# Eight tiles of x requested at once and transposes one product ahead, in an attention and mixture-of-experts kernel

## The diff under test

All eight tiles of x have a buffer and a semaphore of their own and are requested at the start, behind one another on the same queue. `XT` of tile t+1 stands ahead of the product of tile t, and `LN` runs three tiles ahead. Statistics of tiles 4 and 5 come ahead of the first transpose; those of 6 and 7, and one Newton chain for tiles 4 to 7, come behind the first product. The second half of the value weights is requested behind x tile 5 instead of 3; `wqk` still behind tile 7.

```diff
-    o = [("LS", 0), ("LS", 1), ("NW", 0, 2), ("LN", 0), ("LN", 1), ("LS", 2), ("LS", 3), ("NW", 2, 2)]
+    o = [("LS", 0), ("LS", 1), ("NW", 0, 2), ("LN", 0), ("LN", 1), ("LS", 2), ("LS", 3), ("NW", 2, 2),
+         ("LS", 4), ("LS", 5), ("XT", 0), ("LN", 2)]
     for t in range(8):
-        if t in (2, 4):
-            o += [("LS", t + 2), ("LS", t + 3), ("NW", t + 2, 2)]
-        o.append(("XT", t))
-        if t + 2 < 8:
-            o.append(("LN", t + 2))
+        if t + 1 < 8:
+            o.append(("XT", t + 1))
+        if t + 3 < 8:
+            o.append(("LN", t + 3))
         o.append(("V", t, 0))
+        if t == 0:
+            o += [("LS", 6), ("LS", 7), ("NW", 4, 4)]
...
-    xs = [sb(f"xs{i}", [128, D], F32, XSO[i]) for i in range(4)]
+    XSO += [OTH + 27 * KB + 512, OTH + 31 * KB + 512, 120 * KB, 124 * KB]
+    xs = [sb(f"xs{i}", [128, D], F32, XSO[i]) for i in range(8)]
...
-                s.wait_ge(s_st, ti // 2 * 2 + 2 if ti < 8 else ti // 4 * 4 + 4)
+                s.wait_ge(s_st, 2 if ti < 2 else 4 if ti < 4 else ti // 4 * 4 + 4)
...
         q.dma_start(out=bvb[:], in_=bv_in[None, :].partition_broadcast(128)).then_inc(d_bvb, 16)
+        for ti in range(4, 8):
+            load_x(ti)
         for it in ORDER:
             n = it[0]
             if n == "LN":
                 ti = it[1]
                 q.wait_ge(s_ln, ti + 1)
-                if ti < 4:
-                    load_x(ti + 4)
...
-        g.wait_ge(d_x[3], 16)
+        g.wait_ge(d_x[5], 16)
         g.dma_start(out=wv[1][:], in_=wv_in[128:256, :]).then_inc(d_wv[1], 16)
-        g.wait_ge(d_x[3], 32)
+        g.wait_ge(d_x[7], 16)
         for p in range(NP):
             g.dma_start(out=wqk[p][:], in_=wqk_in[p * 128:(p + 1) * 128, :]).then_inc(d_qk[p], 16)
```

More of the change, by code:

```diff
@@ L274, in build_program @@
     d_bvb = sem("d_bvb")
-    d_x = [sem(f"d_x{i}") for i in range(4)]
+    d_x = [sem(f"d_x{i}") for i in range(8)]
     d_xne = sem("d_xne")
@@ L340, in ocount, with xslot, xcount @@
         return sum(1 for i in range(t + 1) if oslot(i) == oslot(t))
+    def xslot(t):
+        return t if t < 8 else t % 4
+    def xcount(t):
+        return 1 if t < 8 else t // 4
     def xnrow(t):
@@ L622, in dve_program @@
                 ti = it[1]
-                v.wait_ge(d_x[ti % 4], 16 * (ti // 4 + 1))
+                v.wait_ge(d_x[xslot(ti)], 16 * xcount(ti))
                 for h in range(2):
-                    v.bn_stats(st6[:, h * 6:(h + 1) * 6], xs[ti % 4][:, h * 512:(h + 1) * 512])
+                    v.bn_stats(st6[:, h * 6:(h + 1) * 6], xs[xslot(ti)][:, h * 512:(h + 1) * 512])
                 v.drain()
@@ L940, in act_program @@
                     s.wait_ge(d_xn[ti % 2], 16 * ((ti - 8) // 2))
-                s.activation(out=xnrow(ti)[:], in_=xs[ti % 4][:], func=AF.Identity, bias=nb_[:, ti:ti + 1],
+                s.activation(out=xnrow(ti)[:], in_=xs[xslot(ti)][:], func=AF.Identity, bias=nb_[:, ti:ti + 1],
                              scale=rs[:, ti:ti + 1]).then_inc(s_ln, 1)
@@ L1019, in load_x @@
         def load_x(ti):
-            q.dma_start(out=xs[ti % 4][:], in_=x_in[ti * 128:(ti + 1) * 128, :]).then_inc(d_x[ti % 4], 16)
+            q.dma_start(out=xs[xslot(ti)][:], in_=x_in[ti * 128:(ti + 1) * 128, :]).then_inc(d_x[xslot(ti)], 16)
         def load_xT(j):
```

## The program it belongs to

```
xn  = layernorm(x)                            # x: 8 x 2048 x 1024, one sequence a core
q, k, v = split(xn @ w_qkv.T + b_qkv)         # 16 heads of 64
att = softmax(q k.T / 8) v                    # local: windows of 256, 128 more keys on each side
a   = att @ w_proj.T + b_proj
top_v, top_i = top_k(xn @ gate_w.T + gate_b, 2)           # 8 experts
f   = sum over the two of softmax(top_v) * ((silu(xn w1 + b1) * (xn w0 + b0)) w2 + b2)
out = x + a + f
```

## Baseline

| what | value |
|---|---|
| median of 3 runs | 1497.63 us (1492.52 to 1501.34) |
| the profiled execution's own time | 1498.32 us |
| its span on the slowest core (core 4) | 1496.6 us |
| spans of the eight cores | 1468.1 to 1496.6 us |
| busy share of the span | PE 86%, DVE 58%, ACT 31%, POOL 31% |
| chain that ended last, by engine | PE 57%, DMA 26%, issue 6%, DVE 4% |

### Profiler output for the unedited kernel

One profiled execution on the slowest core, in us unless ns is written; L12 is line 12 of the kernel. 1 busy time (PEld: TensorE's weight loads), 2 busy tenths in 40 slices (PEclk: granted clock), 3 DMA queues, 4 the chain that ended last, 5 costly groups with the idle time before them and its releaser, 6 DMA issues.

```text
span 1496.6 us, 26835 instructions; the slowest of 8 cores (1468.1 to 1496.6 us)
## 1 busy us (share of the span) xinstructions
PE 1280.3 (86%) x7375; PEld 620.0 (41%) x7514; DVE 861.4 (58%) x3549; ACT 463.3 (31%) x624; POOL 470.3 (31%) x442
## 2 busy tenths in 40 slices
PE   3698789999588688987987998987997999799996
PEld 1344344444343243443443443443443444344442
DVE  4325567786376555654654654654654665356662
ACT  2223334543363132321322322322322232133332
POOL 0100000000000244543543544543544454355551
PEclk9899999999799899998998999998999999899998
DMA  8925702210684776779789786779589587983221
GB/s 215 189 65 165 173 1 69 74 58 15 167 189 131 134 120 109 133 135 175 142 141 165 141 152 107 134 129 170 88 147 148 93 147 123 175 147 66 36 30 29
DMA packets 71399, 180.62 MB, mean 121 GB/s; under 512 B 46615, under 2 KB 46743, under 8 KB 63712
## 3 DMA queue, kind: packets, MB, share of 16 engines
q0 software_dynamic: 60464, 139.92, 54.8%
q1 hardware_dynamic: 10800, 38.98, 7.8%
HBM read 1513.05 MB, written 33.03 MB: 1033 GB/s over the span
## 4 chain that ended last, share of the span: by engine, by line
PE 57%; DMA 26%; issue 6%; DVE 4%; POOL 2%; ACT 2%; DVEq 2%; SPq 0%; ACTq 0%; POOLq 0%
PE ps L544 24%; DMA wex<-wa,idx_d 12%; PE psav L522 12%; DMA sb<-wb,idx_s 9%; PE psg L387 6%; PE psg L371 4%; PE psg L439 3%; POOL wex L1096 2%; DMA ob<-x 1%; PE ps L465 1%; PE psav L488 1%; PE psg L531 1%; DMA out<-ob 1%; PE psav L493 1%; ACT exp L969 1%
## 5 line engine op out<-in xcount | busy, mean ns | idle before, releaser
L544 PE MATMUL ps<-wex,xTb 128*128 (+1 forms) x2443 | 580.2, 390 | 63.9 <-DMA wex<-wa,idx_d 52.1
L544 PEld LDWEIGHTS ps<-wex,xTb 128*128 128x128 bf16 x2496 | 249.6, 100 | 375.6 <-issue 97.8
L1096 POOL DMA_INDIRECT wex<-wa,idx_d x228 | 245.3, 1076 | 306.6 <-PE ps L544 258.8
L522 PE MATMUL psav<-sb,acT 128*128 128x512 bf16 x1210 | 298.4, 389 | 45.0 <-DMA sb<-wb,idx_s 36.5
L918 DVE TENSOR_TENSOR t<-ps,brow 128x512 f32<-128x512 f32 x156 | 107.9, 692 | 382.9 <-PE ps L544 382.2
L1005 ACT ACTIVATE sil<-t 128x512 bf16<-128x512 f32 x156 | 98.3, 630 | 624.3 <-DVE t L918 624.3
L905 DVE STREAM_SHUFFLE brow<-cb 128x128 f32<-128x128 f32 x1248 | 271.3, 295 | 0.0
L522 PEld LDWEIGHTS psav<-sb,acT 128*128 128x128 bf16 x1248 | 116.6, 99 | 160.8 <-issue 53.6
L969 ACT ACTIVATE exp<-ps,c_shift 128x1024 bf16<-128x1024 f32 (+1 forms) x128 | 128.6, 1056 | 123.1 <-PE ps L465 122.3
L929 DVE TENSOR_TENSOR act<-t,sil 128x512 bf16<-128x512 f32 x156 | 108.1, 693 | 34.6 <-issue 34.2
L387 PE MATMUL psg<-xnT,wqk 128*128 128x512 bf16 x490 | 114.3, 383 | 10.6 <-DVE lraw L674 8.7
(11 more groups left out here) (158 smaller groups left out, 853.2 us busy)
## 6 DMA issues: line engine op xcount, KB each, us to landing
xs<-x SPq DMA_DIRECT2D x16, 512.0 KB, 6.7
xTc<-xTc SPq DMA_DIRECT2D x8, 1024.0 KB, 6.9
ob<-x SPq DMA_DIRECT2D x16, 512.0 KB, 5.2
out<-ob SPq DMA_DIRECT2D x16, 512.0 KB, 3.7
wex<-wa POOLq DMA_DIRECT2D x4, 2048.0 KB, 21.6
xn_scratch<-xnr SPq DMA_DIRECT2D x16, 256.0 KB, 7.2
wqk<-wqk POOLq DMA_DIRECT2D x8, 512.0 KB, 19.3
sb<-wb POOLq DMA_DIRECT2D x2, 2048.0 KB, 28.4
```

The costliest lines, as they stand in the source:

```text
L522: m = t.matmul(psav[h][:], acT[s % 2][:, j * 128:(j + 1) * 128], rhs, start=nn == 0 and j == 0, stop=nn == 3 and j == 3)
L544: m = t.matmul(dst, xTb[b % 2][:, k * 128:(k + 1) * 128], rhs, start=k == 0, stop=k == 7)
L1096: g.indirect_dma_start(out=out, out_offset=None, in_=table[:], in_offset=bass.IndirectOffsetOnAxis(ap=idx[:, b:b + 1], axis=0), bounds_che ...
```

## Measured

The kernel now needs 0.6% less time.

The changed kernel takes 1487.59 us (median of 6 runs, 1485.39 to 1489.16) against 1496.74 for the kernel before (median of 6, 1492.52 to 1501.34): 9.15 us less, a ratio of 0.994 with a 95% interval of 0.9919 to 0.9962. In some executions, of every kernel, the cores of one die or of both are granted a lower clock and the time is some per cent longer; the ratios in this document leave those out. The profiled execution took 1487.58 us, with a span of 1486.0 us on its slowest core, core 2.

What follows compares the result with a forecast made beforehand. The prediction took TensorE's waiting in the first 80 us, mostly two layer-norm round trips, as the loss; the gate sum 13 us earlier gives 1497.6 - 13 = about 1485 us, range 1477 to 1493.

Steps and rivals of the forecast that it cites:

- two round trips become one: First 80 us, layer norm: one of two round trips goes; statistics of tiles 6, 7 and a four-tile Newton chain stay, about 6.1 us.
- the 5.55 us: TensorE's idle before the product at 40.58, counted with idling around statistics and a Newton chain filling 43.88 to 50.54.
- the late start: First value product: four more x tiles run beside wv[0], so it starts at 24.6 instead of 21.89 us.
- the pace behind the round trip: Value products from tile 2, starting near 36: 2.5 us a tile brings the gate sum to about 50 or 51 us.
- a product with its transposes needs about 2.5 us warm: Value products on TensorE: at this pace eight need some 20 us, not 42.
- each 1.26 us: Each plain tile's wait for its own transpose's eviction: turning one tile ahead removes most of these steps.
- everything behind shifts along: All behind the front is ordered by semaphores, so the 13 us should reach the end.
- the 13 us: Gain counted at the gate sum, from 64 to about 50 or 51 us, taken whole off 1497.6.
- the weights do not hold the query and key products (QK): QK starts near 66 instead of 79.67, needs its last weight near 90; that weight cannot land much before 70.
- The slow case of the prediction: x tiles and requests ahead delay value weights and wqk until QK stalls: about 1503 us; slower overall was given 0.04.

## Afterwards

### Why the prediction was right, and where it was off

**The cause.** The prediction was 1485 us, within 1477 to 1493; measured were 1487.59. The first 64 us were bound by waiting, not by TensorE's work, and the change shortens the waiting. The kernel became 9.15 us faster (1496.74 to 1487.59) because the gate sum behind the eight first-half value products starts at 51.9 us instead of 63.3 on the mean of the cores. On the slowest core of each kernel the stretch from the first product to the gate sum shrank from 42.1 us (21.89 to 63.99) to 28.5 (23.56 to 52.09). Of these 13.6 us, 9.7 are waits of the value products within the stretch (16.7 us for turned tiles before, 7.0 for evictions after). The other 3.9, an estimate from the starts of the products and transposes, are 3.3 of fewer of them at half pace (7.4 us were lost that way before and 4.1 after) and 0.6 of one transpose that now runs ahead of the first product. Against them stands 1.7 us of a later start, so 11.9 are left.

**The parts of the change need each other for this gate sum.** Its mean start is 63.3 us before and 51.9 changed. Asking for x early with the order left alone makes it 65.5, which is worse. The new order with four x buffers, requested as before, makes it 57.0, because VectorE then waits 9.16 us for x tile 4 ahead of the first eviction; in that kernel the second half of the value weights is also requested ahead of this tile, so the 57.0 do not tell the early requests for x from the later one for the weights. With x early and transposes one tile ahead, but two Newton chains, it is 56.7; with one chain, but no transpose ahead, 56.5 and 57.3. So leaving out one of these three (the new requests, one chain, one tile ahead) gives back 4.6 to 5.7 us at this point. The end times agree with that only roughly: their ratios to before are 1.0011 with early x alone, 0.9969 with the order alone, 0.9937 with two chains, 0.9952 without the transposes ahead and 0.994 with all of it, each with an interval 0.004 to 0.008 wide, so they tell the first of these from the full change and not the others.

**Right: two round trips become one.** The prediction took the idle around each pair of statistics and Newton chain, two round trips through the layer norm, as the main loss and forecast that one remains. One remains: VectorE is taken from 27.74 to 33.87 us, 6.1 us as forecast, and TensorE's product behind it waits 4.35 us. With two chains there were two such gaps of 4.34 us. How a chain reached TensorE in the kernel before is seen in these rows (L361 are the transposes, here of tile 3, L941 ScalarE's layer norm, L949 its eviction of a turned tile):

```profile
34.42 0.61 PE L361 MATMUL psg<-id_bf,xnr 128*128 128x128 bf16 x8
...
37.91 1.24 ACT L941 ACTIVATE xnr<-xs,nb,rs 128x1024 bf16<-128x1024 f32 x1 [5.36 <-DVE nb L649]
...
39.05 1.00 ACT L949 ACTIVATE xnT<-psg 128x1024 bf16<-128x1024 bf16 x1
...
52.98 3.57 PE L371 MATMUL psg<-wv,xnT 128*128 128x512 bf16 x8 [4.84 <-ACT xnT L949]
```

Tile 3 was turned by 35.0 us, but ScalarE, which follows the same list, had the layer norm of tile 4 ahead of its eviction and waited 5.36 us for the chain. In the changed kernel, with the tiles turned one ahead, ScalarE is off the path; VectorE's own eviction still stands behind the chain, and so a gap of 4.35 us is left of 5.55. The prediction also set the 5.55 us beside the chain of 43.88 to 50.54; they belong to the chain of tiles 4 and 5 before it, and the later one is followed by the 4.84 us.

**Right, a little too pessimistic: the late start.** The prediction expected the early x traffic to delay the first product to 24.6 us; it came at 23.56 (23.8 on the mean, 2.4 later than before, and 23.9 with x requested early and the order left alone). The value weights share the transfer engines with more of x: the first half took 12.1 us from request to landing before and 14.2 after (9.54 to 21.65 and 9.16 to 23.32). The Trainium skill states that transfers of all issuing engines run on the same 16 DMA engines and interleave (DMA: Bandwidth & Descriptors, Issuing engines are not separate DMA queues). The trace agrees: the weights that GpSimd requested took 2.1 us longer beside the plain requests for more of x.

**Off: the pace behind the round trip.** From the product of tile 2 to the gate sum the prediction reckoned six tiles at 2.5 us, 15 us, the product and its transposes back to back, and so put the gate sum at 50 or 51 us. The six took 17.3 us (34.76 to 52.09), and the gate sum came near the forecast at 52.09 only because that product began at 34.76 instead of 36: the two errors partly cancel. The step that failed is "a product with its transposes needs about 2.5 us warm". Warm they need 2.3 without a wait, but two things were left out. First, behind the 4.35 us gap TensorE was not warm: the product of tile 2, the transposes behind it and the product of tile 3 took 3.37, 1.06 and 2.16 us, where 1.72, 0.61 and 1.72 are usual later: 2.5 us more. The granted clock from 30 to 40 us was 0.67. Second, the evictions: products waited 0.20, 0.61, 0.60 and 0.60 us, 2.0 in all. The two accumulator banks are handed out in turn, and transposes and products alternate, so every product here gets the same bank and waits for VectorE to empty it (0.69 us an eviction), although the next transposes are already in the other. Before, the wait of 1.26 us for the tile's own eviction covered this, so turning ahead took away about half of each 1.26 us and not most of it. The last two tiles have no transposes behind them, which gives some of this back.

**Off: that everything behind shifts along.** The prediction let the 13 us that it counted at the gate sum reach the end whole. The mean gain was 11.4 us at the gate sum, still 11.4 at the start of the 16 gate products near the start of attention, 10.0 at their end and 8.3 at the end of attention. One part of the loss can be seen. The gate products took 3.61 us before:

```profile
110.25 3.61 PE L395 MATMUL psg<-xTc,cf 128*8 128x256 f32 x16
```

and in the changed kernel:

```profile
98.34 5.28 PE L407 MATMUL psg<-xTc,cf 128*8 128x256 f32 x16
```

Ten microseconds around them in the kernel before: stretch, length, busy time and instructions of PE, PEld, DVE, ACT and POOL, granted clock, DMA share, GB/s.

```profile
107.00:117.00 10.00, 8.11 (x58) 3.50 (x57) 2.81 (x6) 5.65 (x7) 0.00 (x0) 1.00 0.33 108
```

The same view of the changed kernel:

```profile
95.00:105.00 10.00, 8.10 (x50) 3.07 (x49) 1.20 (x3) 4.08 (x6) 0.00 (x0) 0.83 0.14 49
```

The granted clock of the stretch was 1.00 before and 0.83 after: part of it ran at 1.2 instead of 2.4 GHz. On the mean of the cores these products took 3.6 us before and 5.0 after, 1.4 of the 3.1 us lost by the end of attention; where the other 1.7 went was not traced. When the changed kernel was run again they took 4.0 and 9.6 us of gain were left at the end of attention. TensorE waited the same 1.87 us for an exponential just before, in both kernels, so what makes the clock fall in one and not in the other is open. At the very end 9.15 us were measured, with an interval of about 5.7 to 12.1 us (0.0038 to 0.0081 of 1497), which holds both 8.3 and 11.4, but not the 13 of the forecast.

**Right: the weights do not hold the query and key products (QK).** The prediction held that the eight query and key weights, though requested while the engines are full, would land in time. Their requests went out at 27.26 us (24 was forecast, 37.62 before), the transfers stayed dense to about 70 us, and QK, starting at 67.6, took the same 27.79 us as before. The slow case of the prediction, in which late weights stall QK, did not come about.

### What to carry to other kernels

In a start-up where several engines pass small tiles around, read for each gap of the busy engine which link ended it, and count how often a long chain on one engine (here two statistics and a Newton chain, 6 us of VectorE) stands between two evictions: merging two such chains brought the end of this stretch 4.8 us forward, and running the consumer one tile ahead did not hide them. Count with each gap the slow work behind it: the product after such a gap took 3.6 us instead of 1.89. Asking for data early paid here only when the order of the work took it up earlier; alone it delayed the weights that the first product waits for. When two kinds of work alternate over two accumulators, each kind is tied to one of them and waits for its own eviction.

### What the runs showed of the hardware

TensorE paid twice for each long gap: the wait, and the slow work behind it. Two stretches of the kernel before (stretch, length, busy time and instructions of PE, PEld, DVE, ACT and POOL, granted clock, DMA share, GB/s):

```profile
40.00:50.00 10.00, 6.30 (x31) 3.20 (x32) 5.09 (x17) 2.21 (x3) 2.36 (x5) 0.78 0.96 159
50.00:60.00 10.00, 5.70 (x22) 2.60 (x24) 1.77 (x5) 4.30 (x4) 0.00 (x0) 0.66 1.03 192
```

Two stretches of the changed kernel, in the same columns:

```profile
30.00:40.00 10.00, 5.23 (x25) 2.48 (x24) 4.23 (x17) 4.00 (x4) 2.01 (x4) 0.67 1.03 145
40.00:50.00 10.00, 8.13 (x53) 4.24 (x53) 2.08 (x3) 5.63 (x6) 0.00 (x0) 0.98 1.01 190
```

After waits of 4 to 6 us for a tile or its eviction the granted clock of a stretch fell to 0.66 to 0.78, and the product behind such a wait took 3.2 (seven recorded matmuls) to 3.6 us instead of 1.89. After waits of 0.6 us only, the stretch from 40 to 50 us in the changed kernel was granted 0.98. The first product of each kernel is as slow (3.57 and 3.40 us), but for 20 to 30 us the view gives 1.00: the trace holds no record of the clock before 30.7 and 26.6 us on these cores, so for it the low clock is not shown. The Trainium skill gives 426.7 ns from start to start of a 512-column product at 1.2 GHz and 215.7 ns at 2.4 GHz (TensorE: Matmul & The Clock Gate, Wait — 56ns, not 53.3ns?). The traces agree: eight such products took 3.57 us behind a long wait (at 52.98 us in the kernel before, in the stretch granted 0.66) and 1.89 where the clock was high, 1.68 us apart, and an estimate from the page's figures, eight times their difference of 211 ns, is 1.69 us.
